# Embedding bags by one-hot counts: an earlier index load, and one of three roundings moved from VectorE to ScalarE

**Profiler page.** One profiled execution on the slowest core, in us unless ns is written; L12 is line 12 of the kernel. 1 busy time (PEld: TensorE's weight loads), 2 busy tenths in 40 slices (PEclk: granted clock), 3 DMA queues, 4 the chain that ended last, 5 costly groups with the idle time before them and its releaser, 6 DMA issues.

```text
span 698.2 us, 15399 instructions; the slowest of 8 cores (686.0 to 698.2 us)
## 1 busy us (share of the span) xinstructions
PE 601.3 (86%) x5950; PEld 497.7 (71%) x5950; DVE 597.8 (86%) x374; ACT 587.5 (84%) x445; POOL 518.6 (74%) x303
## 2 busy tenths in 40 slices
PE   1879997898998997988799899889899889889987
PEld 1667876677777786786687777767867768768765
DVE  8899978988888897987997899799989898999923
ACT  3889996898897898989889799789889789999950
POOL 8888887877777986975777888698788698798000
PEclk9989998999998999999999899899999999999999
DMA  5276785776676667686677577587667587677620
GB/s 165 75 186 155 205 223 144 199 189 183 169 192 190 176 180 196 173 199 192 164 204 211 127 198 201 155 204 186 199 189 175 162 218 182 185 202 199 187 86 0
DMA packets 54936, 122.65 MB, mean 176 GB/s; under 512 B 31911, under 2 KB 33809, under 8 KB 54866
## 3 DMA queue, kind: packets, MB, share of 16 engines
q1 hardware_dynamic: 19410, 85.69, 39.9%
q0 software_dynamic: 33648, 34.28, 25.1%
q10 hardware_dynamic: 1808, 1.71, 0.9%
HBM read 94.04 MB, written 0.00 MB: 135 GB/s over the span
## 4 chain that ended last, share of the span: by engine, by line
PE 38%; issue 17%; DMA 14%; DVE 13%; ACT 13%; POOL 4%; SPq 0%; DVEq 0%; ACTq 0%; POOLq 0%
PE acc L482 17%; ACT counts L637 11%; PE slots L460 11%; DMA idx<-pair_idx 8%; PE acc L486 6%; DMA hot_low<-hot_low 6%; DVE hot_high L683 6%; PE hidden L528 4%; DVE hot_low L683 3%; POOL bag_part L423 3%; ACT planes L607 2%; DVE planes L713 1%; DVE planes L726 1%; POOL hot_low L432 1%; PE turned L513 1%
## 5 line engine op out<-in xcount | busy, mean ns | idle before, releaser
L637 ACT ACTIVATE counts<-slots 128x1568 fp32r<-128x1568 uint8 x384 | 544.0, 1495 | 81.8 <-PE slots L460 74.7
L423 POOL DMA_INDIRECT bag_part<-tables,bag_idx_sb x200 | 454.1, 2270 | 54.9 <-issue 53.2
L482 PE MATMUL acc<-counts,planes 128*128 128x256 f32 x2016 | 323.9, 303 | 8.7 <-DVE planes L726 6.4
L460 PE MATMUL slots<-hot_low,hot_high 115*128 115x98 bf16 x3072 | 217.5, 215 | 82.0 <-ACT counts L637 31.1
L482 PEld LDWEIGHTS acc<-counts,planes 128*128 128x128 f32 x2016 | 270.7, 198 | 12.1 <-issue 12.1
L460 PEld LDWEIGHTS slots<-hot_low,hot_high 115*128 115x128 bf16 x3072 | 164.6, 101 | 150.8 <-issue 139.2
L683 DVE TENSOR_TENSOR hot_high<-iota,high 114x4096 f16<-114x4096 uint16 x96 | 219.2, 2284 | 0.0
L683 DVE TENSOR_TENSOR hot_low<-iota,low 114x3136 f16<-114x3136 uint16 x96 | 171.6, 1789 | 29.7 <-PE slots L460 20.2
L726 DVE TENSOR_TENSOR planes<-raw,planes 128x1792 fp32r<-128x1792 f32 x72 | 145.8, 2025 | 22.7 <-ACT planes L607 17.7
L432 POOL DMA_DIRECT2D hot_low<-hot_low x88 | 78.6, 893 | 81.6 <-DVE hot_low L683 79.1
L486 PE MATMUL acc<-counts,raw 128*64 128x256 f32 x672 | 92.5, 386 | 0.0
(11 more groups left out here) (36 smaller groups left out, 52.3 us busy)
## 6 DMA issues: line engine op xcount, KB each, us to landing
raw<-tables SPq DMA_DIRECT2D x72, 896.0 KB
hot_low<-hot_low POOLq DMA_DIRECT2D x88, 306.2 KB
raw<-tables SPq DMA_DIRECT2D x24, 448.0 KB
w<-ow_counted SPq DMA_DIRECT2D x24, 256.0 KB
bag_part<-tables,bag_idx_sb POOLq DMA_INDIRECT x200
idx<-pair_idx SPq DMA_DIRECT2D x12, 114.0 KB
raw<-dw_t ACTq DMA_DIRECT2D x1, 1024.0 KB, 8.9
w<-dense_t ACTq DMA_DIRECT2D x1, 512.0 KB, 6.7
```

The lines of the kernel that those rows point to most:

```text
L423: pool.indirect_dma_start(bag_part[:, i, j * D:(j + 1) * D], None, all_rows, bass.IndirectOffsetOnAxis(ap=bag_idx[:, n:n + 1], axis=0), co ...
L460: last = pe.matmul(slots[:, step % SLOTS, i * STRIDE:i * STRIDE + LOW], hot_high[0:K1, r % HOTS, pair // 2, :, pair % 2], hot_low[0:K1, r ...
L482: mm = pe.matmul(acc[:, 0:NB], planes[:, split % RING, first + r, :, :].rearrange("p s d -> p (s d)").bitcast(F32R), counted_row(t, a, r). ...
L637: act.activation(stored(t, k).bitcast(F32R).rearrange("p a r (i s) -> p a r i s", s=2), src, ACT.Copy) \
```

**Old kernel.**

- time, median of 3 runs: 705.19 us (698.97 to 709.57)
- profiled execution: time: 699.75 us
- its span, slowest core (all cores): 698.2 us (686.0 to 698.2)
- TensorE (PE) busy: 601.3 us, 86%
- VectorE (DVE) busy: 597.8 us, 86%
- ScalarE (ACT) busy: 587.5 us, 84%
- GpSimd (POOL) busy: 518.6 us, 74%

**Task.**

```python
def _mlp(x, w1, b1, w2, b2):
    h = jax.nn.relu(x @ w1.T + b1)
    return jax.nn.relu(h @ w2.T + b2)
dense_x = _mlp(dense_features, d_w1, d_b1, d_w2, d_b2)           # 2048 x 512 -> 2048 x 64
pooled = jax.vmap(lambda tbl, idx: jnp.take(tbl, idx, axis=0).sum(axis=1))(emb_tables, sparse_features)
B = dense_features.shape[0]                                       # 26 tables of 12500 x 64, bags of 50
emb_x = jnp.transpose(pooled, (1, 0, 2)).reshape(B, -1)
features = jnp.concatenate([dense_x, emb_x], axis=1)
logits = _mlp(features, o_w1, o_b1, o_w2, o_b2)                   # 1728 -> 512 -> 1
```

**Modification.** The index block for tables 2i and 2i+1 is loaded during table 2i-2, behind that iteration's third piece of rows (step 8 or later), in place of during table 2i-1, behind the fourth piece (step 1 or later). Of the three pieces that are rounded per table, ScalarE rounds the first and the second and VectorE the third; before, ScalarE rounded the first alone. In the very first round VectorE makes the low one-hots of round 1 after the high one-hots of round 0, not before.

```diff
-DVE_ROUNDED = (1, 2)
+DVE_ROUNDED = (2,)
@@ sync engine
                 not_ahead_of(base_step + 1)
                 load_piece(PIECES * (t - 1) + SPLITS)
-                if t % IDX_TABLES == 1 and t > 1 and (t + 1) // IDX_TABLES < IDX_LOADS:
-                    load_idx((t + 1) // IDX_TABLES)
                 if t < NS:
                     not_ahead_of(base_step + 4)
                     load_piece(PIECES * t + 1)
                     not_ahead_of(base_step + 8)
                     load_piece(PIECES * t + 2)
+                if t % IDX_TABLES == 0 and t // IDX_TABLES + 1 < IDX_LOADS:
+                    load_idx(t // IDX_TABLES + 1)
@@ VectorE
-                if r + 1 < NS * ROUNDS:
+                if 0 < r < NS * ROUNDS - 1:
                     low_one_hots(r + 1)
                 if ahead:
                     split_low(t + 1)
                 high_one_hots(r)
                 if not cast_round(r):
                     weight_second(r)
+                if r == 0:
+                    low_one_hots(1)
```

**Predicted.** No engine was taken as saturated; waits hand each other on. 20 + 3 + 3 - 6 = 20 us off a profiled 699.75 us and a median of 705.19 us gave 683 us, range 672 to 698 with 8 chances in 10.

**Effect.** Change in run time: -0.59%.

| | before | after |
|---|---|---|
| median | 702.62 us | 697.77 us (694.51 to 704.72) |
| ratio to before | | 0.9941, 95% interval 0.9916 to 0.9967 |
| profiled execution: time, span | 699.75 us, 698.2 us | 699.03 us, 697.4 us |
| VectorE busy | 597.8 us | 572.5 us |
| ScalarE busy | 587.5 us | 619.4 us |

A forecast was written before the change was run, and what follows sets the result against it.

The forecast's parts named there:

- The index load: VectorE's split of the indices every second table: issued earlier, all 27.8 us of waits go; 20 us off the end, 3 us from matmuls.
- The rounding: Start of a table's sums: ScalarE's added 41 us mostly fills idle time; ScalarE charged 6 us, VectorE credited 3 us.
- The way down: If the loop follows ScalarE, half to all of its 41 us lands on the path, eating 23 us: 700 to 717 us.

**Why the forecast of 683 us was wrong.**

**The main cause.** The change gained 24 us with its early index load and gave some 20 us back with the rounding that it moved to ScalarE. With that rounding GpSimd's indirect gathers start at worse moments of VectorE's work and take longer, the cast DMAs queued behind them go out late, and TensorE waits for them and then runs for a while at its lower clock. With the index load alone the kernel took 678.4 us, with both 697.77 us, and with both but ScalarE's roundings one step earlier 684.0 us. With half of GpSimd's gathers left out, the load alone took 663.41 us and the whole change 661.6 us: no cost of the rounding is left.

**The index load: right, in mechanism and total.** The forecast read from 27.8 us of VectorE waits, and a TensorE wait of 2.83 us behind one of them, that 20 us would come off the end and 3 us more from matmuls that no longer follow an idle stretch. Measured alone: 24 us, and the wait fell to 0.5 us. The split was another one: on the slowest cores TensorE's idle time fell by 13.8 us and its busy time by 7.5 us (601.3 to 593.8). Where the index waits are smaller, the load brings less: with half of the gathers left out they were 14.2 us, and the early load was worth 12.9 us.

**The rounding: the step that failed.** The forecast charged ScalarE 6 us, credited VectorE 3 us, and argued that the added 1.7 us per table would fill time in which ScalarE idles. For ScalarE alone that holds: with half of the gathers the rounding is free, and on the kernel before, without the early load, the rounding by itself made 0.9946. But the net cost of 3 us in the sum was a cost of about 20 us. What was left out is who waits for the rounded piece, and GpSimd's queue. Before, VectorE rounded the second piece and subtracted it in one run; now its subtraction waits for ScalarE, at the start of each table, and its waits for ScalarE's pieces went from 17.7 to 49.7 us. Its instructions then stand elsewhere against GpSimd's, which takes its two or three gathers and its cast of each round in a fixed order. The measured time lies just inside the forecast's 672 to 698 us, but by a large cost that the sum did not have.

**How the delay grows.** This is the changed kernel, timeline of core 1 from 218 to 252 us (start us, duration us, engine, instruction, idle before):

```profile
222.88 1.84 ACT L607 ACTIVATE planes<-raw 128x1792 fp32r<-128x1792 f32 x1
...
224.82 2.03 DVE L726 TENSOR_TENSOR planes<-raw,planes 128x1792 fp32r<-128x1792 f32 x1 [0.80 <-ACT planes L607]
225.77 2.51 POOL L423 DMA_INDIRECT bag_part<-tables,bag_idx_sb  x1 [0.27 <-issue]
...
228.98 2.28 DVE L683 TENSOR_TENSOR hot_high<-iota,high 114x4096 f16<-114x4096 uint16 x1
229.15 3.59 POOL L423 DMA_INDIRECT bag_part<-tables,bag_idx_sb  x1 [0.27 <-DVE hot_low L683]
...
232.15 2.03 DVE L726 TENSOR_TENSOR planes<-raw,planes 128x1792 fp32r<-128x1792 f32 x1 [0.89 <-issue]
...
233.00 2.62 POOL L423 DMA_INDIRECT bag_part<-tables,bag_idx_sb  x1 [0.27 <-issue]
...
234.23 1.78 DVE L683 TENSOR_TENSOR hot_low<-iota,low 114x3136 f16<-114x3136 uint16 x1
...
236.13 2.29 DVE L683 TENSOR_TENSOR hot_high<-iota,high 114x4096 f16<-114x4096 uint16 x1
...
236.50 3.39 POOL L423 DMA_INDIRECT bag_part<-tables,bag_idx_sb  x1 [0.27 <-issue]
...
239.53 2.03 DVE L726 TENSOR_TENSOR planes<-raw,planes 128x1792 fp32r<-128x1792 f32 x1
...
240.15 2.82 POOL L423 DMA_INDIRECT bag_part<-tables,bag_idx_sb  x1 [0.27 <-issue]
...
242.40 1.19 POOL L432 DMA_DIRECT2D hot_low<-hot_low  x1
...
251.12 0.54 PE L460 MATMUL slots<-hot_low,hot_high 115*128 115x98 bf16 x8 [2.39 <-DMA hot_low<-hot_low]
```

And this is the kernel with the early load alone, core 6, timeline of 218 to 248 us, the same stretch of work:

```profile
222.87 2.02 DVE L726 TENSOR_TENSOR planes<-raw,planes 128x1792 fp32r<-128x1792 f32 x1 [0.26 <-ACT planes L607]
...
224.40 1.93 POOL L423 DMA_INDIRECT bag_part<-tables,bag_idx_sb  x1 [0.30 <-issue]
...
225.70 1.79 DVE L683 TENSOR_TENSOR hot_low<-iota,low 114x3136 f16<-114x3136 uint16 x1 [0.81 <-PE slots L460]
...
227.23 1.73 POOL L423 DMA_INDIRECT bag_part<-tables,bag_idx_sb  x1 [0.30 <-issue]
...
227.41 2.29 DVE L683 TENSOR_TENSOR hot_high<-iota,high 114x4096 f16<-114x4096 uint16 x1
...
229.26 1.87 POOL L423 DMA_INDIRECT bag_part<-tables,bag_idx_sb  x1 [0.30 <-issue]
...
230.80 2.02 DVE L726 TENSOR_TENSOR planes<-raw,planes 128x1792 fp32r<-128x1792 f32 x1
...
232.04 2.25 POOL L423 DMA_INDIRECT bag_part<-tables,bag_idx_sb  x1 [0.30 <-issue]
...
232.88 1.78 DVE L683 TENSOR_TENSOR hot_low<-iota,low 114x3136 f16<-114x3136 uint16 x1
...
234.59 1.55 POOL L423 DMA_INDIRECT bag_part<-tables,bag_idx_sb  x1 [0.30 <-issue]
...
235.56 1.19 POOL L432 DMA_DIRECT2D hot_low<-hot_low  x1
```

The same five gathers take 2.51 + 3.59 + 2.62 + 3.39 + 2.82 = 14.93 us in the first and 1.93 + 1.73 + 1.87 + 2.25 + 1.55 = 9.33 us in the second. The reason stands in the rows: each gather ends 1.4 to 1.5 us after the end of the VectorE instruction that runs when it starts. The one at 229.15 us starts 0.17 us into a comparison (an instruction that makes one-hots) that ends at 231.26 us, and ends at 232.74 us; the one at 227.23 us in the second starts 0.26 us before the end of a comparison, and ends at 228.96 us. This holds for most gathers: of the 200 on core 1 of the changed kernel, 167 start with over 0.3 us of a VectorE instruction left, and 146 of these end 1.35 to 1.55 us after its end; the 26 that start while VectorE is idle take 1.60 us in the median. The time left of VectorE's instruction at a gather's start is 1.00 us in the mean there and 0.84 us on the slowest core with the load alone, where the mean gather takes 2.42 and 2.23 us.

The cast of the low one-hots that are ready at 234.23 + 1.78 = 236.0 us goes out at 242.40 us, 6.4 us late; in the second it goes out 0.9 us after they are ready (232.88 + 1.78 = 234.7, then 235.56). Of the 6.8 us between the two casts, 5.6 us are the five gathers; VectorE's low one-hots are only 1.4 us later. The late cast lands when TensorE has already waited for 2.39 us. Over all 88 casts, from the end of the low one-hots to the start of GpSimd's cast, the mean is 2.8 us with the whole change and 1.6 us with the load alone, on these cores.

Between the first counts of one table and of the next lie about 25.5 us in most tables where no cast is late. In the six tables of the changed kernel where TensorE waits some 3 us for casts it is 28.5 to 30.0 us (mean of the eight cores), and in the same tables with half of the gathers left out 25.3 to 25.4 us. The wait is not all of it, since TensorE's clock falls behind it. The granted clock is 1.00 from 244 to 251 us on core 1 and 0.50, the level of 1.2 GHz, from 253 to 255 us, after the wait of 2.39 us; fourteen matmuls that start in that stretch take 2.78 us, at a mean clock of 0.69, and the fourteen of the next step, at 1.00, 1.94 us:

```profile
253.60 2.78 PE L486 MATMUL acc<-counts,raw 128*64 128x256 f32 x14
...
256.79 1.94 PE L486 MATMUL acc<-counts,raw 128*64 128x256 f32 x14
```

In the mean of the eight cores the whole change has 22.7 us of cast waits and the load alone 13.1 us, and by the granted clock 32 us against 21 us at 1.2 GHz. As an estimate, the 11 us more at half the clock cost up to 5.5 us; with 9.6 us of waits that makes 15 of the 18.3 us by which the mean span is longer (688.6 against 670.3 us).

**The way down, named in the forecast, came near in size, for the wrong reason.** It said that if the loop follows ScalarE, half to all of its 41 us eat the gain of 23 us and the kernel ends at 700 to 717 us; from the profiled 699.75 us those terms give 697 to 718 us. ScalarE is not what the loop follows: with half of the gathers, and ScalarE busy for 616.6 of 661.2 us, the whole change ran at the pace of the load alone. Its price appears when the roundings stand elsewhere: with them one step earlier TensorE waited 60.1 us for ScalarE in place of 33.5 us, and with them two steps earlier 74.3 us, and that kernel took 711.53 us.

**What stays open.** The Trainium skill, SBUF — State Buffer, section Who interferes with whom, says that VectorE's copies and casts in a two-port mode, and its instructions with two SBUF inputs against GpSimd's reads, shut GpSimd out of ports that they share. The trace agrees for the second kind: the comparisons (`hot_high`, `hot_low`) and the subtractions have two SBUF inputs, and the gathers end 1.4 to 1.5 us behind them. By the first kind the 24 casts taken off VectorE should have shortened the gathers. With the rounding alone they did, slightly, 2231 ns against 2270 ns; with the whole change they are longer, 2419 ns, so the number of casts is not what decides here.

That VectorE's wait for the rounded piece is what moves its instructions against the gathers is argued from the rows and from the run with the roundings one step earlier. That run does not prove it alone: its mean gather is hardly shorter (2351 against 2382 ns over the eight cores), and its slower undisturbed tables (26.1 against 25.5 us) give GpSimd more time for the same queue. The early load alone with its one rounding a step earlier was not run, so part of the 14 us may have nothing to do with the second rounding. Halving the gathers also took DMA traffic away, and its share was not measured apart. And 684.0 us against 678.4 us leaves some 6 us for the rounding even at its better place.

**What to carry to other kernels.**

When work moves from one engine to another, ask who waits for its result and what stands behind that wait in the consumer's order, not only whether the new engine has idle time: 24 roundings that fitted into ScalarE's idle time cost 20 us through the gathers and casts of another engine. Place the moved work as early as its inputs and its own engine's deadlines allow, and try the neighbouring places: one step earlier gave 684.0 us, two steps 711.53 us, as placed 697.77 us. Measure the parts of a joint change apart, since here the better kernel was one part alone, at 678.4 us.

**What the runs showed of the hardware.**

One form of indirect gather issued by GpSimd, 200 times in the changed kernel, took from 952 to 4223 ns (from the trace's view of its line: duration min, median, max):

```profile
L423 POOL DMA_INDIRECT bag_part<-tables,bag_idx_sb x200: 952/2434/4223, 15.1 to 642.5; - x100
```

The spread is not noise. It follows what is left of VectorE's running instruction when the gather starts: the two have a correlation of 0.95 over the 200 gathers of this core, and a gather ends 1.4 to 1.5 us after that instruction in most cases. A mean duration of such an instruction is thus a property of the schedule around it, not of the instruction: 2206 ns with the rounding alone and 2382 ns with the whole change, in the mean of the eight cores.

The cast DMA that GpSimd issues took 8.7 us from the start of its issue until TensorE went on in the stretch above (242.40 to 251.12), and the chain of waits has one of 10.79 us, in the changed kernel and with the load alone. A cast that goes out 6.4 us late and takes 8.7 us needs 15.1 us, by estimate more than the 12.7 us of the two rounds, half a table of some 25.4 us, that VectorE works ahead.
